# Layer 3 of a four-layer graph network: the tile of rows that SyncE loads one by one gets two buffers in place of one

## The diff under test

`single` has two buffers, used by cycles in turn. SyncE begins the loads of cycle c when the adds of cycle c - 2 are done, not those of cycle c - 1. At the end of each cycle it waits until all rows of it have landed. VectorE's buffer goes by the number of the cycle over both halves, and its program now has all seven turns of a half written out one after the other, where before (`peeled`) the first was written out and a loop ran the other six.

```diff
-        single = m.sb("T3_single", [P, F])
+        single = m.sb("T3_single", [P, 2, F])
...
                 if b + 2 < 2 * nt:
                     load_attr(b + 2)
-                if b % MRING == 0 and b:
-                    need(sp, S["c_made"], NG * b)
+                c = b // MRING
+                if b % MRING == 0 and c >= 2:
+                    need(sp, S["c_made"], NG * MRING * (c - 1))
                 t, part = mine * BG + BG - 1, P // MRING
                 numbers = K["dir_numbers"][t % QT:t % QT + 1, t // QT, :]
                 for e0 in range(b % MRING * part, (b % MRING + 1) * part, ONE_LOAD):
                     at = some_offsets(sp, numbers, e0, ONE_LOAD, 2 * NW * P - 1)
                     for u in range(ONE_LOAD):
-                        sp.dma_start(single[e0 + u:e0 + u + 1, :], table[ds(at[u], 1), :]).then_inc(S["single3"].sem, 16)
+                        sp.dma_start(single[e0 + u:e0 + u + 1, c % 2, :], table[ds(at[u], 1), :])\
+                            .then_inc(S["single3"].sem, 16)
+                if b == mine:
+                    sp.wait_ge(S["single3"].sem, 16 * P * (c + 1))
...
                             made = nc.vector.tensor_tensor(msg[:, r, e - 1, :], bank[:, (e - 1 - s) * F:(e - s) * F],
-                                                           single[:, :], ALU.add)
+                                                           single[:, (half * bodies + i) % 2, :], ALU.add)
...
-                peeled(v, nt // MRING, body)
+                for i in range(bodies):
+                    body(i, False)
```

## What the kernel has to compute

```python
def _directional_msg(x, src, dst, edge_attr, req, W1, b1, W2, b2, n_nodes):
    x_j = x[src]
    req_e = jnp.broadcast_to(req, (src.shape[0], req.shape[-1]))
    m = jnp.concatenate([x_j, edge_attr, req_e], axis=-1)
    h = jax.nn.relu(m @ W1 + b1) @ W2 + b2
    return jax.ops.segment_sum(h, dst, num_segments=n_nodes)
...
h_in = _directional_msg(x, src_f, dst_f, edge_attr[:E], req, W1f, b1f, W2f, b2f, n_nodes)
h_out = _directional_msg(x, src_b, dst_b, edge_attr[E:], req, W1b, b1b, W2b, b2b, n_nodes)
h = (1.0 + eps) * x_self + h_in + h_out
return jax.nn.relu(h @ Wu + bu)
```

## The kernel as it stood

| | |
|---|---|
| median of 3 runs | 7249.15 us (7248.9 to 7253.89) |
| profiled execution: its own time, its span | 7247.3 us, 7245.7 us |
| mean granted TensorE clock | 0.687 |
| busy share of the span: PE, PEld, DVE, ACT, POOL | 55%, 48%, 50%, 14%, 62% |
| SyncE's loads of single rows in layer 3 (L2558) | 1792, starting 6134.8 to 7175.5 us |
| GpSimd's gathers in layer 3 (L2568) | 770, starting 6131.7 to 7163.1 us |
| adds of gathered rows (L2598), of single rows (L2602) | 224 and 14, the last starting 7184.1 and 7184.4 us |

### Its profile

How to read it: one execution, slowest core, us unless ns; L and a number is a source line. 1 busy time by engine, 2 the same in 40 slices (tenths; PEclk the granted TensorE clock), 3 DMA queues, 4 the chain that set the end, 5 groups by cost and what they waited for, 6 DMA issues and landing times. The chain is left out here.

```text
span 7245.7 us, 137918 instructions
## 1 busy us (share of the span) xinstructions
PE 4019.0 (55%) x24617; PEld 3497.4 (48%) x24625; DVE 3614.7 (50%) x8657; ACT 1017.4 (14%) x2017; POOL 4490.1 (62%) x4705
## 2 busy tenths in 40 slices
PE   1035774666658888877777833333533334555554
PEld 0023554555547777666767623323433333544444
DVE  8999876666658777534444322222322223322233
ACT  2000001222225433311111100000100000111111
POOL 3777776777760100077777477777477775766773
PEclk6555555666669999966666766666766666777787
DMA  2000002333346200211111211111311112222221
GB/s 73 2 2 3 3 14 75 108 108 107 106 105 237 85 0 0 78 54 53 54 54 54 102 55 55 55 55 55 108 55 55 55 55 63 60 54 52 60 55 40
DMA packets 447319, 446.13 MB, mean 62 GB/s; under 512 B 329692, under 2 KB 355894, under 8 KB 446642
## 3 DMA queue, kind: packets, MB, share of 16 engines
q0 software_dynamic: 149168, 259.29, 12.8%
q1 hardware_dynamic: 278278, 128.07, 6.6%
q10 hardware_dynamic: 19424, 54.71, 2.0%
HBM read 339.63 MB, written 108.40 MB: 62 GB/s over the span
## 5 line engine op out<-in xcount | busy, mean ns | idle before, releaser
L2255 POOL DMA_INDIRECT Y_rows<-scratch_Y,rel_rows x2282 | 2172.6, 952 | 894.0 <-issue 761.1
L2412 PE MATMUL acc<-Y_rows,onehot 128*128 x5040 | 979.2, 382 | 1318.5 <-SPq L2193 1194.4
L2412 PEld LDWEIGHTS acc<-Y_rows,onehot 128*128 128x128 f32 x5040 | 944.7, 293 | 1346.9 <-issue 1346.9
L2307 DVE TENSOR_SCALAR onehot<-col,loc,edge_weight 128x128 f32<-128x128 f32 x2520 | 668.4, 364 | 1409.2 <-PE acc L2412 1331.9
L2568 POOL DMA_INDIRECT T_rows<-scratch_T,dir_rows x770 | 734.9, 954 | 340.5 <-issue 229.7
L1429 POOL DMA_INDIRECT Q_rows<-scratch_Q,rows x806 | 765.7, 950 | 278.0 <-issue 231.8
L953 POOL DMA_INDIRECT scratch_rec<-scatter_recs,scatter_rows x756 | 750.8, 993 | 242.8 <-issue 223.9
L1581 PE MATMUL psum_h<-PN,onehotT 128*128 x1612 | 521.4, 464 | 406.6 <-ACT attr_termsT L1536 211.2
L1581 PEld LDWEIGHTS psum_h<-PN,onehotT 128*128 128x128 f32 x1612 | 422.8, 321 | 471.0 <-issue 434.2
L2686 PE MATMUL acc<-w1e_wide,attrT 112*128 112x128 f32 x1568 | 286.7, 336 | 409.9 <-DVE messages L2598 380.0
L2686 PEld LDWEIGHTS acc<-w1e_wide,attrT 112*128 112x128 f32 x1568 | 251.7, 241 | 436.2 <-DVE messages L2598 391.7
(11 more groups left out here) (488 smaller groups left out, 6637.6 us busy)
## 6 DMA issues: line engine op xcount, KB each, us to landing
Y_rows<-scratch_Y SPq DMA_DIRECT2D x5376, 0.5 KB
Y_rows<-scratch_Y ACTq DMA_DIRECT2D x3584, 0.5 KB
scratch_c<-c_gamma ACTq DMA_DIRECT2D x62, 832.0 KB
c_in<-scratch_c SPq DMA_DIRECT2D x62, 832.0 KB, 4.4
scratch_Y<-Y_window SPq DMA_DIRECT2D x75, 512.0 KB, 2.6
Y_rows<-scratch_Y,rel_rows POOLq DMA_INDIRECT x2282
T_single<-scratch_T SPq DMA_DIRECT2D x1792, 0.5 KB
scratch_rec<-rec_sb SPq DMA_DIRECT2D x1664, 0.0 KB
```

Source lines behind the costliest of these rows:

```text
L2255: nc.gpsimd.indirect_dma_start(rows[:, to, :], None, table, bass.IndirectOffsetOnAxis(ap=K["rel_rows"][:, t:t + 1], axis=0))\
L2307: made = nc.vector.tensor_scalar(oh[:, h, u, :], K["col"][:, 0:P], loc[:, t], K["weight"][:, t], ALU.is_equal, ALU.mult)
L2412: added = nc.tensor.matmul(ps[:, ds(win[u], P)], oh[:, h, u, :], rows_f[:, ds(at[u], F)], start=False, stop=True, skip_group_check=True)
```

## Forecast, written ahead of the run

Before, single-row loads waiting on adds bound layer 3 at 75 us a cycle; afterwards GpSimd would, at 69. Savings 49 + 7 + 11 = 67 us, 7249.15 - 67 = about 7182 us, 8 times in 10 within 7173 to 7200.

## On the chip

The kernel now needs 0.92% less time.

| | before | after |
|---|---|---|
| median | 7249.02 us (4 runs, 7241.74 to 7253.89) | 7183.14 us (4 runs, 7182.08 to 7184.17) |
| ratio, 95% interval | | 0.9908, 0.9896 to 0.9921 |
| profiled span | 7245.7 us | 7182.5 us |
| GpSimd's gathers in layer 3, first and last start | 6131.7 and 7163.1 us | 6131.4 and 7112.5 us |
| last add of single rows starts | 7184.4 us | 7122.8 us |

The account below looks back on a forecast made before the run.

Parts of the forecast that it names:

- GpSimd's stops behind the adds of each fourth batch go: Layer 3: GpSimd's stops of about 6 us, waiting for adds to free its rows buffers, vanish: minus 49.0 us.
- The ring and GpSimd's cycle: Layer 3: single-row loads and adds held GpSimd to 75 us a cycle; two buffers give SyncE 67.5 to 68, GpSimd 69.
- The end: After GpSimd's last gather, the last add no longer waits for single rows: another 11 us saved.
- The change of halves: Last batch of layer 3's first half, held 13 us for single rows; GpSimd's 16.9 us stop shrinks by about 7.
- the turn starts 13 us sooner: Between layer 3's halves: the first half's last batch is no longer held; 6 of the 13 us already counted.
- The rival for a slower end: SyncE's added landing wait delays the next attributes; 13 waits of 1.5 us, about 7268 us; chance of slower 0.01.

## Afterwards

### Why the prediction was right

The prediction was 7182 us, as 7249 - 67, within 7173 to 7200; 7183.14 us were measured. The main cause of the gain: before the change SyncE could refill its one tile only after the add that read it, which made a ring of 75 us a cycle against GpSimd's 69 us, and the second buffer lets SyncE go on without waiting for that add, so that GpSimd sets the pace. With that early start alone taken back, and all else of the change kept, the kernel took 7248.52 us (0.9997 of before, 0.9987 to 1.0007). With one buffer, but half of the single rows fetched in blocks so that the ring was shorter than GpSimd's cycle, it took 7182.56 us.

The steps, by the two profiled spans (7245.7 and 7182.5 us, 63.2 apart):

| step of the prediction | predicted | measured |
|---|---|---|
| GpSimd's stops behind the adds of each fourth batch go | 49.0 | 49.0 to 0.9: 48.1 |
| its stop at the change of halves (16.9 us) shrinks | 7 | 16.9 to 15.5: 1.4 |
| from GpSimd's last gather to the last add | 11 | 21.35 to 10.35: 11.0 |
| not in the sum: GpSimd's small other stops and pace, and the start of the stage | 0 | about 1.1 |
| not in the sum: from the last add to the end | 0 | 61.3 to 59.7: 1.6 |

**The ring and GpSimd's cycle: right.** The prediction had GpSimd at 69 us a cycle by itself and SyncE at 67.5 to 68, just under it. They came out as 69.06 ((7112.45 + 1.25 - 6131.43 - 15.46) / 14) and as 67.4 and 67.0 us. That the two lie so close did not matter. With 53 gathers a cycle in place of 55 the kernel took 7149.5 us, 33.6 us less for 28 gathers of 1.25 us: GpSimd's gathers are paid nearly one for one now. Before the change the stops were smaller than the delay that caused them: the adds of a fourth batch were held 12.5 to 13 us, and GpSimd stopped for 6. It works a batch ahead, into the other rows buffer, which absorbs the difference. That is why the gain was to be read from GpSimd's stops (49.0 us) and not from VectorE's 182.7 us of waiting for the single rows.

**The end: right.** Before the change SyncE's single rows held the last batch's adds too, and the prediction took 11 us for it. Nothing follows there that could absorb the delay, so the whole hold counts but for the time that GpSimd's own rows take to land: 11.0 us.

**The change of halves: the term was mis-sized**, 7 us predicted and 1.4 measured. The step that the turn starts 13 us sooner, 6 of which are already counted, held: the adds of the last batch of the first half start 35.5 us earlier, of which 22.7 us are the four stops up to there, 12.5 the hold and 0.25 the earlier start. What failed is the silent step that the work of the turn takes as long as before. From those adds to the gather that ends GpSimd's stop it took 43.7 us before and 48.6 after. The two ends of this stretch, and the copying of the sums out of PSUM in it, before:

```profile
6651.82 0.69 DVE L2598 TENSOR_TENSOR messages<-acc,T_rows 128x512 f32<-128x512 f32 x1 [16.83 <-DMA T_single<-scratch_T]
...
6682.51 2.06 ACT L2640 ACTIVATE STf<-acc 128x512 f32<-128x512 f32 x4 [21.65 <-PE acc L2666]
...
6695.51 0.99 POOL L2568 DMA_INDIRECT T_rows<-scratch_T,dir_rows  x1 [16.89 <-DVE messages L2598]
```

and after:

```profile
6616.35 0.69 DVE L2602 TENSOR_TENSOR messages<-acc,T_rows 128x512 f32<-128x512 f32 x1 [4.69 <-DMA T_rows<-scratch_T,dir_rows]
...
6647.49 2.06 ACT L2645 ACTIVATE STf<-acc 128x512 f32<-128x512 f32 x4 [22.70 <-PE acc L2671]
...
6664.91 0.98 POOL L2572 DMA_INDIRECT T_rows<-scratch_T,dir_rows  x1 [15.46 <-DVE messages L2602]
```

Up to the copying it is 30.7 us before and 31.1 after; from the copying to the gather it is 13.0 and 17.4. So 4.4 of the 4.9 us arise behind the start of the copying. TensorE shows why. That part, before the change (window, PE, PEld, DVE, ACT, POOL busy, granted clock, DMA share, GB/s):

```profile
6682.00:6695.00 13.00, 7.03 (x42) 5.19 (x42) 7.02 (x23) 4.55 (x10) 0.00 (x0) 0.92 0.09 10
```

and after:

```profile
6647.00:6665.00 18.00, 11.75 (x41) 8.02 (x40) 7.62 (x27) 4.88 (x11) 1.98 (x3) 0.50 0.11 18
```

The granted clock was 0.92 there before and 0.50 after. The clearing of the accumulator and the first matmuls after it, before and then after:

```profile
6684.86 1.46 PE L1330 MATMUL acc<-zeros 128*128 128x512 bf16 x6 [2.38 <-ACT STf L2640]
...
6687.07 1.16 PE L2686 MATMUL acc<-w1e_wide,attrT 112*128 112x128 f32 x8 [0.53 <-ACT attrT L2629]
```

```profile
6650.01 2.77 PE L1330 MATMUL acc<-zeros 128*128 128x512 bf16 x6 [2.56 <-ACT STf L2645]
...
6653.74 2.07 PE L2691 MATMUL acc<-w1e_wide,attrT 112*128 112x128 f32 x8 [0.53 <-ACT attrT L2634]
```

The same matmuls take up to 1.9 times as long at the lower clock, and here they are on GpSimd's path: it waits for the adds, and the adds wait for these matmuls. It is not the chance of one trace: the clearing took 1.46 us in the kernel before and in the one with the early start taken back, and 2.58 to 2.77 us in the four in which GpSimd sets the pace. In the kernels of the long ring TensorE had stood idle for about 17 us, until some 32 us before the clearing (clock 0.50), and from about 6 us after that idle time it ran at 1.00 up to the last 2.6 us before GpSimd's gather. In the other four its longest idle time in the 50 us before the turn was 5 to 6.4 us, and the clock fell to 0.50 some 2 us before the copying out began (in one of them 1.4 us after); in two it came back to 1.00 for 3 to 4 us on the way. The length of the turn goes with it: from the adds to GpSimd's gather 43.7 us in both kernels of the long ring, 48.6 and 48.7 in the two that stayed at 0.50, 46.1 and 47.1 in the two where it came back. Why the clock falls there in the one rhythm and not in the other was not tried.

**The rival for a slower end was wrong.** It had SyncE's new wait for landing delay the next attributes, so that the ring stays closed and 1.5 us a cycle come on top, to 7268 us. The wait costs SyncE 1.4 us (67.4 against 66.0 us a cycle), but without it, with a semaphore each for even and odd cycles, the kernel took 7181.24 us at a ratio of 0.9899 (0.9882 to 0.9915), the same within the intervals. As SyncE's 67.4 us are shorter than GpSimd's 69.06, the wait lies off the path. The wait is there because all rows count on one semaphore, and with two cycles in flight early rows of the next could fill the count of this one. The Trainium skill, "DMA: Bandwidth & Descriptors", section "Why a DMA increments its semaphore by 16 and not by 1", says the same of two DMAs in flight that share one semaphore, and advises one semaphore per in-flight slot. No run here shows such a mix-up; the runs only show that the two ways take the same time here, within a few us.

**Luck in the sum.** The turn gave 5.6 us less than was said, the stops 0.9 less, and the parts outside the sum gave 2.7 more, so that the spans differ by 63.2 us and not 67; the kernel before itself varies by 16 us (7241.1 to 7257.06 in 13 runs). That the median came out 1 us from the forecast is more than the terms deserve. The three terms as measured make 60.5 us, and only the parts that nobody forecast bring them near it.

### What to carry to other kernels

When a buffer is refilled only after its reader is done, add up the whole ring (the fill, the landing, the read) and compare it with the cycle of the next slowest engine: the gain of a second buffer is the difference, here 75 - 69 us for each cycle that follows another in its half (35.5 us over the six of the first half), and neither the length of the fill nor the reader's waiting time. Read it from the stops of the engine that will be the limit afterwards, and count the last cycle by itself, as there the whole delay shows. Where a serial stretch without such slack lies between two pipelined halves, check TensorE's granted clock in it: here it was 0.50 after the change against 0.92 before, and the stretch took 4.4 us longer.

### What the runs showed of the hardware

TensorE was granted a lower clock in the turn between the halves once its long idle times were gone: 0.50 of full speed (the 1.2 GHz level) in the 18 us there after the change against 0.92 in the 13 us before it, and the clearing of the accumulator went from 1.46 to 2.77 us. The rest was as the rows of before had it: a gather of 128 rows occupies GpSimd for 0.95 + 0.30 us, and SyncE issues 32 loads of one row in 14.3 to 14.8 us, 0.45 to 0.46 us each.
